# Value products of two neighbouring key blocks back to back: the first of each two waits four tiles longer

**Profile.** One profiled execution on the slowest core, in us unless ns is written; L12 is line 12 of the kernel. 1 busy time (PEld: TensorE's weight loads), 2 busy tenths in 40 slices (PEclk: granted clock), 3 DMA queues, 4 the chain that ended last, 5 costly groups with the idle time before them and its releaser, 6 DMA issues.

```text
span 928.9 us, 14194 instructions
## 1 busy us (share of the span) xinstructions
PE 869.9 (94%) x4394; PEld 538.3 (58%) x4394; DVE 534.3 (58%) x1570; ACT 500.8 (54%) x955; POOL 275.6 (30%) x414
## 2 busy tenths in 40 slices
PE   4879997988999999999999999999999999999995
PEld 2656654655556655566666565565656655565553
DVE  6432521365567677665768676766677758750213
ACT  3555455515556665645565565646556555546641
POOL 2200276604776454142624141031411000002001
PEclk9899999997999999999999999999999999999996
DMA  5000000000000000000000000000000000000000
GB/s 163 1 1 0 1 1 1 0 1 2 1 1 1 2 1 1 1 1 12 1 2 1 1 1 1 1 1 13 1 1 2 1 1 1 1 13 1 1 8 4
DMA packets 7928, 5.86 MB, mean 6 GB/s; under 512 B 1776, under 2 KB 6832, under 8 KB 7856
## 3 DMA queue, kind: packets, MB, share of 16 engines
q1 hardware_dynamic: 7856, 4.96, 1.8%
HBM read 3.77 MB, written 1.05 MB: 5 GB/s over the span
## 4 chain that ended last, share of the span: by engine, by line
PE 85%; ACT 4%; DVE 3%; issue 2%; POOL 2%; SPq 1%; DMA 1%; DVEq 0%; ACTq 0%; POOLq 0%
PE psum L542 15%; PE psum L560 14%; PE psum L573 14%; PE psum L562 13%; PE psum L495 6%; PE psum L419 5%; PE psum L607 4%; PE psum L621 3%; PE psum L522 2%; PE psum L533 2%; PE psum L639 2%; ACT region L705 2%; PE psum L641 2%; PE psum L640 2%; DVE region L947 1%
## 5 line engine op out<-in xcount | busy, mean ns | idle before, releaser
L741 ACT ACTIVATE region<-psum 128x512 f32<-128x512 f32 x544 | 318.0, 598 | 239.2 <-PE psum L562 227.4
L947 DVE TENSOR_REDUCE region<-psum 128x1 f32<-128x512 f32 (+3 forms) x576 | 333.0, 598 | 168.1 <-PE psum L542 164.5
L560 PE MATMUL psum<-qT,kT 97*128 97x512 f32 x544 | 248.6, 457 | 2.3 <-DMA qT<-neg_maxT 1.0
L542 PE MATMUL psum<-kT,qT 96*128 96x512 f32 (+3 forms) x640 | 233.3, 399 | 3.2 <-DVE region L947 1.8
L562 PE MATMUL psum<-qT,kT 96*128 96x512 f32 x544 | 216.5, 398 | 0.0
L542 PEld LDWEIGHTS psum<-kT,qT 96*128 96x128 f32 x640 | 121.8, 191 | 115.9 <-DVE region L947 48.5
L573 PE MATMUL psum<-region,val 128*32 128x512 f32 x1088 | 143.3, 609 | 0.7 <-ACT region L741 0.7
L560 PEld LDWEIGHTS psum<-qT,kT 97*128 97x128 f32 x544 | 103.5, 190 | 57.2 <-ACT region L741 30.7
L1124 POOL TENSOR_SCALAR_AFFINE_SELECT region<-region 128x512 f32<-128x512 f32 x64 | 40.0, 635 | 264.1 <-ACT region L741 263.4
L562 PEld LDWEIGHTS psum<-qT,kT 96*128 96x128 f32 x544 | 104.3, 192 | 20.3 <-issue 7.5
L895 DVE TENSOR_REDUCE hmax<-psum 128x1 f32<-128x1024 f32 x32 | 39.2, 1225 | 81.2 <-PE psum L641 79.4
(11 more groups left out here) (164 smaller groups left out, 882.9 us busy)
## 6 DMA issues: line engine op xcount, KB each, us to landing
X<-in_x SPq DMA_DIRECT2D x4, 256.0 KB, 4.3
out<-region SPq DMA_DIRECT2D x3, 256.0 KB, 2.3
wall<-in_w_all SPq DMA_DIRECT2D x1, 408.0 KB, 3.3
weg<-in_w_eg SPq DMA_DIRECT2D x1, 288.0 KB, 3.7
weu<-in_w_eu SPq DMA_DIRECT2D x1, 288.0 KB, 4.1
staging<-in_w_nope SPq DMA_DIRECT2D x1, 256.0 KB, 2.9
staging<-in_w_out SPq DMA_DIRECT2D x1, 256.0 KB, 3.2
wed<-in_w_ed SPq DMA_DIRECT2D x1, 256.0 KB, 4.1
```

The source lines that it names most:

```text
L542: last = nc.tensor.matmul(psum[:, MX_BANKS[m % MB], 0:k1 - k0], qT[0:2 * KD, i % 3, h * P:(h + 1) * P], kT[0:2 * KD, 0, k0:k1], start=True ...
L560: nc.tensor.matmul(psum[:, tile_bank(n), :], kT[0:2 * KD + 1, 0, j * P:(j + 1) * P], qT[0:2 * KD + 1, i % 3, cols], start=True, stop=False)
L741: nc.scalar.activation(pb[:, n % SLOTS, :], psum[:, tile_bank(n), :], ACT.Exp, scale=SCALE_B).then_inc(tile_exp, 1)
L947: last = nc.vector.tensor_reduce(part_max[:, i % 2, h, c:c + 1], scores[:, 0:diag], AX.X, ALU.max)
```

**Starting point.**

| What | Value |
|---|---|
| Time, median of 3 runs (lowest, highest) | 926.23 us (923.57, 928.5) |
| Span of the profiled execution | 928.9 us, mean granted TensorE clock 0.977 |
| PE busy | 869.9 us, 94% of the span |
| DVE, ACT, POOL busy | 534.3 us (58%), 500.8 us (54%), 275.6 us (30%) |
| Chain that ended last | PE 85%, ACT 4%, DVE 3% |
| Value products L573 | 1088 matmuls of 128x512, 143.3 us busy together |
| Exponential L741 | 544 of 128x512, mean 598 ns |
| Row maximum L947 | 576, mean 598 ns |

**Computes.**

```python
x = x + spin_attention(layernorm(x))                 # first layer
h = rmsnorm(layernorm(x))                            # second layer
q, k = rope(h @ Wq), rope(h @ Wkva)                  # one latent key and value for all 16 heads
att = where(tril, einsum('bhqd,bhkd->bhqk', q, k) / 8, -inf)
y = einsum('bhqk,bhkd->bhqd', softmax(att), v)       # the value products
x = x + (h + y @ Wo) + moe(...)
```

**Change tried.** The wait of a value product, in tiles, is set by its key block. "turn" is the key block's number. An off-diagonal product with an even number smaller than i-1 now waits four tiles more, which puts it in the same place of the list as that of the next key block. The products of one place are now ordered by "turn" and no longer by when they were appended. The diagonal product keeps its place; key block 0, which shared that place, moves to the place of key block 1 for every i from 2 on.

```diff
             if g == 3:
-                wait = AV_LAG + (4 if j == i and i > 0 else 0)
-                late.append((slot + wait, len(late), ("av", i, j)))
+                turn = i if j == i else j
+                wait = AV_LAG + (4 if j == i and i > 0 else 4 * (turn % 2 == 0 and turn < i - 1))
+                late.append((slot + wait, turn, ("av", i, j)))
```

**Outcome.** Change in run time: -0.45%.

The kernel after takes 923.19 us (median of 20 runs, 920.67 to 928.71); the kernel before took 926.9 us in the same series (20 runs, 923.57 to 933.45). The ratio is 0.9955, with a 95% interval of 0.9936 to 0.9975: about 4 us faster, where 11 were forecast.

A forecast was written before the change was run, and what follows sets the result against it. TensorE was taken to bound the second attention. 42 joins at 0.31 us gain 13 us, less 2 us given back in waits, leaving the 11 us forecast: 915 us, range 908 to 922.

The forecast's parts named there:

- The price of a join: Value products in the second attention: each product that joins another saves TensorE about 0.31 us.
- The count: Places with value products in TensorE's list: 121 before, 79 after, so 42 joins and a 13 us gain.
- three banks cushion that. I take off 2 us: Longer stretches of maxima let VectorE fall behind somewhat, cushioned by three banks; 2 us of the gain is given back.
- What TensorE saves there should shorten the run almost fully: Second attention: TensorE is busy 94% of the span, its score products waiting only 1.8 us for VectorE's maxima.
- The cost at block ends: Last tiles of even query blocks: TensorE waits for 598 ns exponentials, half a microsecond in seven blocks, estimated 3.5 us.
- The way to a slower time: 0.3 us waiting for full banks after each of 56 new pairs: 17 us lost, 930 us; slower has chance 0.04.
- ScalarE's exponential as the main wait: Follow-up theory: two score banks and ScalarE take the gain; with light exponentials, stretch 8 us or more shorter than partner's.

**Why the prediction was right in direction and wrong in size.**

The prediction was 915 us, 908 to 922; the kernel takes 923.19 us, against 926.9 before. The main cause: placing the value products of two key blocks back to back does save TensorE 13.3 us, but 9.1 us of them came back as waits. Half of that is VectorE, which lost the pauses between single products in which it used to catch up with the row maxima: with its maxima cut to 128 columns in both kernels, the same change brought 8.8 us instead of 4.2. (These are times of one stretch of the trace, from the first output matmul of query block 3 to that of block 15, where the granted clock was 1.00 and the change acts.) Most of the other half, 3.5 us, arose where a pair crosses the end of an even query block.

- **The price of a join was right.** A join is a value product that moves next to another, so that TensorE changes from full-width matmuls to matmuls of 32 columns and back once and not twice. The price was read off the one pair that the old order already had, 0.31 us each; over all of them it measured 0.32 us (1.18 us for a lone product, 2.04 for a pair). The count was right too: TensorE's list had 121 places with value products before and 79 after. (The rule as written gives 80; in block 1 the old pair stays.) The Trainium skill, "TensorEngine Tiling (Array Packing)", Key Properties, says that changing the tiling mode drains TensorE. The trace agrees as far as it can: around a product of 32 columns the steps are 0.32 and 0.34 us where 0.24 is usual.
- **The step that failed: "three banks cushion that. I take off 2 us".** These 2 us stood for VectorE and the block ends together; 9.1 us were measured. VectorE alone cost 4.6 us (8.8 - 4.2), all of it in query blocks 4 to 9, which the change made 2.9 us slower, and 1.8 us faster with the maxima cut. With pairs only from block 10 on, those blocks were back at 239.13 us (239.39 before), and the stretch was 610.75 us instead of 613.94. The Trainium skill, "TensorEngine Tiling (Array Packing)", PSUM Bottleneck, says that tiling makes TensorE faster but not the emptying of PSUM, which may become the bottleneck. Here only the order changed and not the tiling, and it was again the emptying, by VectorE, that took back part of the gain.
- **"What TensorE saves there should shorten the run almost fully" failed with it.** It rested on the 1.8 us that TensorE's score products waited for VectorE's maxima before the change. That was one line of three: with the waits for the masked maxima of the diagonal and for the row joined from all of them the list shows 5.9 us. And the sum of waits is no measure of what is in reserve. VectorE kept up because each lone value product gave it time to catch up; behind one in block 9 it was even idle for 0.78 us. With the products in pairs that pause is 1.56 us there and comes half as often, and VectorE has no break between two pairs; over the whole run its waits for score products stayed at 164 to 165 us, in 136 pieces instead of 165. The waits shown for VectorE rose by 3.9 us.
- **The cost at block ends: right in size, partly by luck, and then discounted.** In even query blocks both last products move into the next block, so the last tiles stand without anything between them. The prediction put TensorE's wait there on exponentials of 598 ns and estimated 3.5 us, "less what those tiles lose already". With that one pair left apart, even blocks became 1.6 us shorter although 1.9 us of joins were given up: 3.5 us. But after the change the last wait at four of the six block ends is for the row of maxima that a DMA brings to the next block, not for an exponential, and with exponentials over half the columns in both kernels the change brought 0.8 us in even blocks, against 0.6 with full ones. How the 3.5 us divide between the two was not measured.
- **The way to a slower time had the right kind of wait in the wrong places.** It put 0.3 us of waiting behind each of 56 new pairs; 9.1 / 56 = 0.16 us was measured on average. It was not spread: blocks 11, 13 and 15 together gained 4.4 of 15 x 0.32 = 4.8 us, while blocks 4 to 9 lost.
- **ScalarE's exponential as the main wait was refuted.** With exponentials over half the columns in both kernels the change brought only 2.8 us.

4.6 and 3.5 us make 8.1 of the 9.1. They were measured in separate runs and need not add exactly; the last 1 us is not assigned. No run gave the maxima more banks or brought the row of maxima earlier, which would test the two causes from the other side.

**What to carry to other kernels.**

Work of the bounding engine can also be a pause for the engines that it feeds: before bunching such work, compare what the engine behind it needs in the now longer stretch with what the producer delivers there, block by block, and not the total of its waits. Here VectorE was busy for 70% of the time of blocks 4 to 9 before the change and for 59% of blocks 10 to 15, and only the first group became slower; of the orders tried the shortest stretch was that with pairs only from block 10 on (610.75 us, against 613.94 with all pairs). Together with the last pair of even blocks left apart it was not tried. And when one kernel's clock differs between executions, cut the traces at the same instruction and compare stretches, not spans.

**What the runs showed of the hardware that was not expected.**

- The idle time that the profile prints is smaller than the delay. In block 9 before, a maximum that started 0.62 us after the matmul before it (0.23 is usual) was shown with 0.23 us of idle time, and a delay inside a row of two matmuls with none. In all, the waits that TensorE's list shows for VectorE, for the exponential and for the row of maxima rose by 5.6 us (7.8 to 13.4), where 9.1 are missing.
- The granted clock fell in the run with the last two products of even blocks apart to 0.87 and 0.96 of the full 2.4 GHz in two slices of 10 us in block 9 (means, so a part of each at 1.2 GHz), after a slice in which TensorE was busy for 9.4 of 10 us, with waits for VectorE; the block took 1.6 us longer than after the change. The kernel after, with the same waits there, kept 1.00. When such a fall comes was not settled.
